# A two-layer graph network on one core: later score stores, moved splits and projections, and GpSimd making the low part of the adjacency tiles

## What was changed

SyncE issues the last two stores of the left scores, and the broadcast loads behind them, some pairs later. GpSimd makes ct_lo for pairs 8 to 31 (`POOLED = 8`), with its own semaphore `ctlo_pool`; VectorE keeps pairs 0 to 7. ScalarE and VectorE take pair 4's cast and subtraction before the loop over pairs. They split agg of group 0 earlier within step 4 of the loop. TensorE's last four projections stand further back among the last exponential products. GpSimd's small work on the variances (`rsqrt_of_var2`, the code that was a loop before) comes between its subtractions.

```diff
@@ -44,6 +44,7 @@
     RING = 4
 
     TAIL = 4
+    POOLED = 8
 
     ctx = ExitStack()
     with ctx:
@@ -174,6 +175,7 @@
 
         c_in = [sem(f"c_in{i}") for i in range(4)]
         cthi_done, ctlo_done, a_used = sem("cthi_done"), sem("ctlo_done"), sem("a_used")
+        ctlo_pool = sem("ctlo_pool")
         qleft_done = sem("qleft_done")
         relu_done, exp_done, mask_done = sem("relu_done"), sem("exp_done"), sem("mask_done")
         ehi_done, elo_done, e_used = sem("ehi_done"), sem("elo_done"), sem("e_used")
@@ -205,6 +207,13 @@
 
         def quarters(q, n):
             return slice(q * QT, (q + n) * QT)
+
+
+        def wait_cols_lo(eng, m):
+            if m < POOLED:
+                eng.wait_ge(ctlo_done, m + 1)
+            else:
+                eng.wait_ge(ctlo_pool, m - POOLED + 1)
 
         def flat(t):
             return t[:, :, :].rearrange("p j n -> p (j n)")
@@ -284,7 +293,7 @@
                 if m < 4:
                     sp.wait_ge(inc_done, ALL_PARTS)
                 else:
-                    sp.wait_ge(ctlo_done, m - 3)
+                    wait_cols_lo(sp, m - 4)
                     sp.wait_ge(mask_done, m - 3)
                 sp.dma_start(flat(c[m % 4]), adj_t[m]).then_inc(c_in[m % 4], 16)
 
@@ -295,13 +304,11 @@
 
             for m in range(NP):
                 load_pair(m)
-                if m == 3:
-                    store_left(2)
-                    spread_left(2)
-                if m == 5:
-                    store_left(3)
-                if m == 6:
-                    spread_left(3)
+
+                if m in (8, 12):
+                    store_left(m // 4)
+                if m in (10, 14):
+                    spread_left((m - 2) // 4)
                 if m >= PG and m % PG == PG - 1 and m // PG < NG:
                     store(m // PG - 1)
             for i in range(NG - 1, len(batches)):
@@ -379,13 +386,27 @@
             x1_to_lo(L - 1)
             x1_to_lo(L)
 
-            for i, (b, n) in enumerate(batches):
+            def cols_lo(m):
+                pool.wait_ge(cthi_done, m + 1)
+                pool.tensor_tensor(flat(ct_lo[m % RING]), flat(c[m % 4]), flat(ct_hi[m % RING]).bitcast(F32),
+                                   ALU.subtract).then_inc(ctlo_pool, 1)
+
+            def rsqrt_of_var2(i):
+                b, n = batches[i]
                 s = slice(b % GB, b % GB + n)
                 pool.wait_ge(mv2_done, b + n)
                 pool.tensor_scalar(var2[:, s], mv2[:, s, 1:2].rearrange("p b o -> p (b o)"), LN_EPS, 1.0,
                                    ALU.add, ALU.mult).then_inc(var2_done, 1)
                 pool.wait_ge(var2_done, i + 1)
                 pool.tensor_tensor(rstd2[:, s], var2[:, s], minus_half[:, s], ALU.pow).then_inc(rstd2_done, 1)
+
+            for m in range(POOLED, NP):
+                cols_lo(m)
+
+                if m > PG and m % PG == 4:
+                    rsqrt_of_var2(m // PG - 1)
+            for i in range(NG - 1, len(batches)):
+                rsqrt_of_var2(i)
 
         @block.scalar
         def _(act):
@@ -574,13 +595,14 @@
             exp_hi(0)
             h_to_hi(L)
             x1_to_hi(L)
+            cols_hi(4)
             relus(2)
             exp_hi(1)
             exps(2)
 
             for m in range(NP):
                 g, kp = m // PG, m % PG
-                if m + 4 < NP - 1:
+                if 4 < m + 4 < NP - 1:
                     cols_hi(m + 4)
                 if m + 4 == NP - 2:
                     cols_hi(NP - 1)
@@ -590,11 +612,13 @@
                     final(g - 1)
                 if m + 2 < NP:
                     exp_hi(m + 2)
+                if m == 4:
+                    agg_to_hi(0)
                 if m + 3 < NP:
                     exps(m + 3)
                 if m == 4:
                     left_factors()
-                if kp == 4:
+                if kp == 4 and g > 0:
                     agg_to_hi(g)
                 if kp in (6, 7) and m < NP - 1:
                     gate_pair(2 * g + kp - 6)
@@ -884,6 +908,7 @@
             mask(1)
             exp_lo(0)
             h_rest(L)
+            cols_lo(4)
             exp_lo(1)
             mask(2)
 
@@ -891,21 +916,21 @@
                 g, kp = m // PG, m % PG
                 if kp == 0 and g > 0:
                     combine(g - 1)
-                if m + 4 < NP - 1:
+                if 4 < m + 4 < POOLED:
                     cols_lo(m + 4)
-                if m + 4 == NP - 2:
-                    cols_lo(NP - 1)
                 if m + 2 < NP:
                     exp_lo(m + 2)
                 if kp == 0 and g > 0:
                     sigmoid_sum(g - 1)
+                if m == 4:
+                    agg_to_lo(0)
                 if m + 3 < NP:
                     mask(m + 3)
                 if kp == 0 and g > 0:
                     moments(g - 1)
                 if kp == 1 and g > 0:
                     finish(g - 1)
-                if kp == 4:
+                if kp == 4 and g > 0:
                     agg_to_lo(g)
                 if kp in (6, 7) and m < NP - 1:
                     gated_neighbours(2 * g + kp - 6)
@@ -1038,7 +1063,7 @@
 
             def agg_pair(m):
                 g, kp = m // PG, m % PG
-                pe.wait_ge(ctlo_done, m + 1)
+                wait_cols_lo(pe, m)
                 if g == 0:
                     pe.wait_ge(x1lo_done, 2 * kp + 2)
                 if m == 0:
@@ -1114,17 +1139,13 @@
                     project_g(b + 1)
             for r in range(GB):
                 for m in range(NP - TAIL, NP):
-                    if r == 0 and m == NP - 2:
-                        project_g(NB - GB)
-                        project_g(NB - GB + 1)
                     if r == 0:
                         exp_ready(m)
                     for j in range(2):
                         last = exp_blocks(m, j, r)
+                        if r < 2 and m == NP - 2:
+                            project_g(NB - GB + 2 * r + j)
                 last.then_inc(e_used, 1)
-                if r == 0:
-                    project_g(NB - GB + 2)
-                    project_g(NB - GB + 3)
 
 
 _OUT = (2048, 256)
```

## The program it belongs to

```python
# x (2048, 256), adj (2048, 2048), float32; adj has few non-zeros
def layer0(cur, m):
    head = (m > 0)
    head = head / max(sqrt(sum(head * head, -1)), 1e-12)
    inc = m + head
    return (inc @ cur) / sum(inc, -1)

def layer1(x, adj):
    ts = adj @ x                                   # both adjacencies are adj
    attn_a = sigmoid(concat([ts, x], 1) @ Wa.T + ba)
    attn_b = sigmoid(concat([ts, x], 1) @ Wb.T + bb)
    h = x @ W_sa
    scores = (h @ a_l)[:, None] + (h @ a_r)[None, :]
    e = where(adj != 0, exp(-leaky_relu(scores, 0.01)), 0)
    x_a = (e / (sum(e, 1) + 1e-5)) @ h
    x_b = adj @ (x @ W_gcnb) + b_gcnb
    return sigmoid(attn_a * x_a + attn_b * x_b)

x = layernorm(x + layer0(x, adj))
x = layernorm(x + layer1(x, adj))
```

## Baseline

| | |
|---|---|
| time, median of 3 runs | 354.05 us |
| profiled execution: its own time | 353.63 us |
| profiled execution: span | 351.8 us |
| TensorE busy (matmul) | 337.8 us, 96% |
| VectorE busy | 274.2 us, 78% |
| ScalarE busy | 264.4 us, 75% |
| GpSimd busy | 58.8 us, 17% |
| granted TensorE clock, mean | 0.998 |

### One profiled run, no edit

How to read it: one execution, slowest core, us unless ns; L and a number is a source line. 1 busy time by engine, 2 the same in 40 slices (tenths; PEclk the granted TensorE clock), 3 DMA queues, 4 the chain that set the end, 5 groups by cost and what they waited for, 6 DMA issues and landing times.

```text
span 351.8 us, 6502 instructions
## 1 busy us (share of the span) xinstructions
PE 337.8 (96%) x2460; PEld 319.8 (91%) x2460; DVE 274.2 (78%) x478; ACT 264.4 (75%) x364; POOL 58.8 (17%) x113
## 2 busy tenths in 40 slices
PE   8898999999999999998998999999999999999992
PEld 7898999999999999987987989899999899898892
DVE  3578988888888888786678658987669976688775
ACT  4668677888888873869889849988869998497630
POOL 1317133222322222220000001100003000020012
PEclk9999999999999999999999999999999999999999
DMA  7967333353375103344733311441302623111001
GB/s 237 360 226 238 122 121 122 120 150 130 133 115 197 60 1 126 115 91 75 156 106 115 119 60 61 160 143 60 119 2 92 208 76 105 61 62 60 2 15 45
DMA packets 13662, 40.14 MB, mean 114 GB/s; under 512 B 3392, under 2 KB 5568, under 8 KB 11968
## 3 DMA queue, kind: packets, MB, share of 16 engines
q1 hardware_dynamic: 13632, 39.74, 35.6%
HBM read 37.63 MB, written 2.11 MB: 113 GB/s over the span
## 4 chain that ended last, share of the span: by engine, by line
PE 70%; DVE 12%; DMA 10%; ACT 3%; issue 2%; POOL 1%; POOLq 0%; SPq 0%; ACTq 0%; DVEq 0%
PE e_acc L937 13%; PE e_acc L939 13%; PE e_acc L938 13%; PE agg L937 6%; PE agg L938 5%; PE agg L939 5%; DMA sl_scratch<-nodecols 3%; PE e_acc L933 3%; PE agg L933 3%; DMA rows<-adj_t 3%; DVE e_lo L781 2%; PE g_out L937 2%; PE g_out L939 2%; PE g_out L938 2%; DMA rows<-adj 2%
## 5 line engine op out<-in xcount | busy, mean ns | idle before, releaser
L939 PE MATMUL e_acc<-h_hi,e_lo 128*128 128x258 f32 x256 | 72.3, 282 | 0.0
L938 PE MATMUL e_acc<-h_lo,e_hi 128*128 128x258 f32 x256 | 72.3, 282 | 0.0
L937 PE MATMUL e_acc<-h_hi,e_hi 128*128 128x258 f32 x256 | 72.2, 282 | 0.0
L937 PE MATMUL e_acc<-x_hi,blk_hi 128*128 128x256 f32 x224 | 64.2, 286 | 0.0
L939 PE MATMUL e_acc<-x_hi,blk_lo 128*128 128x256 f32 x224 | 63.0, 281 | 0.0
L938 PE MATMUL e_acc<-x_lo,blk_hi 128*128 128x256 f32 x224 | 62.8, 280 | 0.0
L781 DVE TENSOR_TENSOR e_lo<-e,e_hi 128x1024 fp32r<-128x1024 f32 x32 | 39.1, 1223 | 20.5 <-ACT e_hi L525 20.4
L937 PE MATMUL agg<-ct_hi,x_hi 128*128 128x512 f32 x128 | 50.4, 394 | 2.4 <-DVE agg_lo L787 1.4
L939 PE MATMUL agg<-ct_hi,x_lo 128*128 128x512 f32 x128 | 50.1, 392 | 0.0
L938 PE MATMUL agg<-ct_lo,x_hi 128*128 128x512 f32 x128 | 50.1, 391 | 0.0
L938 PEld LDWEIGHTS e_acc<-h_lo,e_hi 128*128 128x128 f32 x256 | 48.4, 189 | 1.1
(11 more groups left out here) (125 smaller groups left out, 653.5 us busy)
## 6 DMA issues: line engine op xcount, KB each, us to landing
c<-adj_t SPq DMA_DIRECT2D x32, 512.0 KB, 3.3
rows<-adj SPq DMA_DIRECT2D x13, 1024.0 KB, 4.8
x<-x SPq DMA_DIRECT2D x3, 512.0 KB, 6.6
rows<-adj_t SPq DMA_DIRECT2D x3, 512.0 KB, 5.8
out<-z SPq DMA_DIRECT2D x3, 512.0 KB, 3.2
rows<-adj SPq DMA_DIRECT2D x2, 512.0 KB, 6.9
sl_rows<-sl_scratch SPq DMA_DIRECT2D x4, 256.0 KB, 5.7
w_f<-w_cat SPq DMA_DIRECT2D x1, 520.0 KB, 6.1
```

The source lines that it names most:

```text
L937: nc.tensor.matmul(dst, hi, mv_hi, start=start, stop=False)
L938: nc.tensor.matmul(dst, hi, mv_lo, start=False, stop=False)
L939: return nc.tensor.matmul(dst, lo, mv_hi, start=False, stop=stop)
```

## Expected

The prediction took TensorE to bound the kernel where the change acts. Of 3.3 us of its waits some 2.8 us were expected back, 354.05 - 2.8 = 351.2 us, with a range of 350.2 to 353.4 us.

## Measured

New time over old: 1.0485, so slower.

The changed kernel takes 370.66 us (median of 4 runs, 369.87 to 371.29) against 353.84 us before it: a ratio of 1.0485, 95% interval 1.0455 to 1.0516. It is 16.8 us slower, where 2.8 us less was forecast.

What follows compares the result with a forecast made beforehand.

Steps and rivals of the forecast that it cites:

- TensorE is the bound; only its own waits can be won, 3.3 us, of which 2.8 us come back: From 280 to 320 us TensorE is busy all 40.00 us; four waits behind 120 us total 3.3 us, some 2.8 us regained.
- A GpSimd subtraction of 1,024 columns takes some 2.6 us: GpSimd's ct_lo: estimated from some 2.2 ns a column at 2.6 us, against 1,214 ns on VectorE.
- GpSimd keeps up on average: Over the pairs: TensorE takes about 5.4 us a pair, so GpSimd with 2.6 us per ct_lo keeps up.
- 1.4 us more latency fits in the lead of a pair: ct_lo on GpSimd: its 1.4 us more latency was to fit in the lead of a pair.
- A sum over a stretch in the middle of a group: Busy times from 280 to 320 us: TensorE 40.00 us, VectorE 31.11, ScalarE 32.35, GpSimd 2.94.
- Only pairs 30 and 31, cast back to back, may come a little late: ct_lo of pairs 30 and 31 on GpSimd: the only ones that might come a little late; no size given.
- That GpSimd and VectorE hold each other up, by 0.5 us at each mask and e_lo: Over 24 pairs, large tiles read at once would put ScalarE behind TensorE: about 358 us; slower had chance 0.10.
- old waits: TensorE behind 120 us: 1.4 us for agg_lo, 1.0 for pair 4's ct_lo, 0.5 and 0.4 before last projections; 3.3 us together.

## Looking back

### Why the prediction was wrong

**The main cause.** The change ran 370.66 us against 353.84 us because GpSimd makes ct_lo of the pairs at the ends of groups. It makes them late, and while it makes them it holds VectorE up. With six of GpSimd's 24 pairs, two at each end of a group, given back to VectorE, the kernel took 352.88 us, a ratio of 1.0013 to the kernel before; with all of them given back it took 351.08 us. It works in two ways.

- **GpSimd's order.** The work on a group's variances stands between the ct_lo of pairs 12 and 13 (20 and 21, 28 and 29) and waits for VectorE's moments. GpSimd was idle for 8.96 us, ct_lo of pair 13 began 6.0 us after its input was ready, and TensorE waited 4.9 us for it, 12.8 us at the three ends. These are all the waits of TensorE in layer 1 but one of 0.2 us.
- **VectorE and GpSimd take turns.** Beside a ct_lo of 2.4 us a mask of 1.22 us took 3.42 us, an e_lo 2.50 us, and a z instruction of 0.40 us 2.43 us; the other way round, a ct_lo took 3.53 us beside a mask. Four z beside three ct_lo took 7.52 us, since each of three z waited for one whole ct_lo. ScalarE then stood for 5.9 us at most for an e_lo, 17.5 us at the three ends. This agrees with the Trainium skill, SBUF — State Buffer, section "Who interferes with whom": GpSimd and VectorE share a pair of SBUF ports, which one instruction holds to its end while the other waits. VectorE can need it for `tensor_scalar`, except for the form that writes out its accumulator, and it needs it for two inputs from SBUF while GpSimd's instruction reads SBUF. By that rule z made to write out its sum is free, and it was: 0.47 us in the midst of ct_lo.

In the changed kernel only the first way shows in TensorE's waits: each of the three long ones began before the first z was held, and none behind them is for VectorE's late results. The hold has a small share in them, as it delayed the moments once: coef, an instruction of 0.16 us in front of them, took 1.85 us. That the hold of z costs nothing more there is put down to the stops themselves, which, with the slow clock behind them, give VectorE some 6.7 us each (an estimate: a third of 12.8 us of waits and of 7.3 us at the lower clock) against the 6.1 us that it loses; this is argued and not shown. With the order mended the hold did reach TensorE, and the kernel was no faster, as follows.

Mending one way leaves the other. With the variances one pair later, ct_lo of pair 13 was ready 2.1 us before TensorE read it, yet the kernel took 373.00 us, since a mask and z were held, and TensorE waited 10.8 us for agg_lo. With z in the free form it took 371.25 us, since the order's waits stayed (11.3 us) and e_lo and mask were held in z's place. With both it took 368.45 us, of which the z instructions in the free form, twice as many, make some 1.9 us a group: a mask took 3.42 us and an e_lo 3.21 us, so the hold went over to the large instruction that VectorE had next.

**Step by step.**

- TensorE is the bound; only its own waits can be won, 3.3 us, of which 2.8 us come back: right. With the moves alone (all of ct_lo on VectorE) the trace lists no wait of TensorE behind 120 us, and the time was 351.08 us, 2.4 us under the 353.45 us of the kernel before on that chip.
- A GpSimd subtraction of 1,024 columns takes some 2.6 us: nearly right, 2.43 us. GpSimd keeps up on average, too: it was busy 116.8 of 369.5 us.
- "1.4 us more latency fits in the lead of a pair": this step failed. It counted only the longer subtraction, and took for granted that GpSimd starts it when its input is ready. At the ends of groups it did not: the diff puts a wait for VectorE's moments between two ct_lo, a queue in order passes it on to what stands behind, and ct_lo began 6.0 us late, a cost for which the sum has no term. The lead was far too short for that. In the kernel before, at the first end of a group, VectorE's last step in front of pair 13 read

```profile
218.32 1.19 DVE L771 TENSOR_TENSOR ct_lo<-c,ct_hi 128x1024 fp32r<-128x1024 f32 x1
```

  and TensorE's first matmul that reads that pair

```profile
220.02 0.40 PE L937 MATMUL agg<-ct_hi,x_hi 128*128 128x512 f32 x1
```

  That is ready at 219.51 us and used at 220.02 us: 0.5 us to spare. The longer subtraction by itself did fit: with the variances one pair later GpSimd had pair 13 ready 2.1 us before its use. A sum over a stretch in the middle of a group showed VectorE with 9 us of idle time in 40, and said nothing on this place.
- "Only pairs 30 and 31, cast back to back, may come a little late": they were not waited for. Pairs 13, 21 and 29 were.
- That GpSimd and VectorE hold each other up, by 0.5 us at each mask and e_lo, stood as the strongest way to a slower time, and slower had a chance of 0.10. The mechanism was right. Its size and place were not: e_lo was 1,292 ns on average in the changed kernel against 1,223 ns, and the masks were not longer. In the middle of a group ct_lo falls for the most part in the time in which VectorE waits for e_hi. The hold bites at the ends of groups, where GpSimd has ct_lo one behind the other: the four z took 6.1 us longer each time.
- The clock was left out. TensorE, full until then at the full clock, was granted 0.50 for the 5 us behind a wait of 4.9 us. Its busy time grew by 7.3 us in all with the same matmuls, so each of the three stops costs some 2.4 us more than its length.

The sum then reads: 12.8 us of waits for ct_lo and 7.3 us at the lower clock, less 3.3 us of old waits, is 16.8 us of the 17.7 us by which the span grew; the rest is in small gaps.

**What stays open.** How much the order would cost with nothing held was not run by itself. The trace of the kernel with z in the free form shows 3.7 us for one end, with nothing before it held by more than 0.3 us, and the change of clock comes on top. The kernel with six pairs given back stands 0.9 points of ratio above the one with all given back. Its trace has 2.8 us of waits where the other has none; 1.8 us of them are for a ct_lo that stood behind one z held for 2.49 us by GpSimd's ct_lo of pair 31, and what made the other 1.0 us stays open.

### What to carry to other kernels

Before work goes to an engine that looks idle, read from the trace when each result is ready and when it is used at the tightest place, here the end of a group, and not the mean idle time of a stretch. Read the receiving queue in order, and ask of every wait in it what stands behind. GpSimd and VectorE did not work as two free engines here: look for instructions of one that last as long as the other's, since the profile books that as busy time; and when one suspected cause is undone without gain, look in that run's trace for the one that took its place.

### What was not expected of the hardware

Four short VectorE instructions next to a row of GpSimd instructions do not wait once but each time: three of the four z took 2.43 us or a little more, one for every ct_lo. A very small instruction was held as well: one of 128x4 that took 0.16 us before took 1.85 us. One changed form of instruction (the sum written out) was not held at all beside GpSimd, 0.47 us, at 0.08 us more for the reading of the sum. And a stop of TensorE of 4.9 us was followed by some 5 us at half the clock, which cost some 2.4 us more, half as much again as the stop itself. It was not so each time: with the variances later and z in the free form, TensorE stopped twice for some 3.2 us to wait for agg_lo. In the 4.3 us behind the first stop the mean granted clock was 0.60, in the 4.8 us behind the second it was 1.00.
